# Attention block and quantised feed forward on eight cores: side jobs moved between engines, second-product pieces and channel tiles rescheduled

## The edit

In attention each step's TensorE work is issued in two halves: one score tile, half of the tile ahead, one product with V, and the same again. The row of maxima for the first head is copied by ScalarE instead of VectorE; ScalarE's reciprocal of the softmax sums is one 128-row exponential instead of two of 64 rows. The 28 sums of |w| are accumulated by GpSimd (max(w,0)*2, minus w, added up) in units 0 to 6.

In the feed forward the float32 buffer becomes a ring of 36 channel tiles (nine groups of four), so a new tile goes where an already older one lay. Of the quantising, 8 channel tiles of 32 are multiplied by VectorE into int16 and converted by ScalarE; the other 24 are multiplied and rounded by GpSimd. The scale comes from SBUF instead of PSUM. Absmax transposition and scale move into the first step of the next block. Each later step carries one piece of the second product; two pieces of block 2 move behind the last first product. The final norm goes to ScalarE for blocks 0 to 2, and the last half block is finished token tile by token tile, with its weights preloaded.

```diff
     def p2_free(self, e, k):
         if k >= 2:
             e.wait_ge(self.sem["p2_act"], k - 1)
-        if k - 2 in self.m_slots:
-            e.wait_ge(self.sem["m_dve"], self.m_slots[k - 2] + 1)
-
-    def pe_p1(self, e, g):
+    def pe_p1(self, e, g, h):
...
-        for g in range(16):
-            self.pe_p1(e, g)
-        self.pe_m(e, 0)
-        for g in range(16, LEAD):
-            self.pe_p1(e, g)
+        for g in range(LEAD):
+            self.pe_p1(e, g, 0)
+            self.pe_p1(e, g, 1)
+            if g == 15:
+                self.pe_m(e, 0)
         for g in range(NG + 3):
-            if g < NG:
-                self.pe_s2(e, g, 0)
-                self.pe_s2(e, g, 1)
+            for hp in range(2):
+                if g < NG:
+                    self.pe_s2(e, g, hp)
                 if g + LEAD < NG:
-                    self.pe_p1(e, g + LEAD)
-                if self.f_at(g):
-                    self.pe_f(e, g // 16 + 3, g % 16 - 9)
-                if self.m_at(g):
-                    self.pe_m(e, g // 16 + 1)
-                if self.w_at(g):
-                    self.pe_wsum(e)
-            for a in self.av_items(g):
-                self.pe_av(e, a)
+                    self.pe_p1(e, g + LEAD, hp)
+                for a in self.av_items(g):
+                    self.pe_av(e, a, hp)
+            if self.f_at(g):
+                self.pe_f(e, g // 16 + 3, g % 16 - 9)
+            if self.m_at(g):
+                self.pe_m(e, g // 16 + 1)
+            if self.w_at(g):
+                self.pe_wsum(e)
...
+        q = self.qmt(m, 0)
+        e.activation(self.qm[64:66, q:q + 512], self.p2(k)[64:66, :], AF.Copy)
...
-        if n:
-            e.wait_ge(s["nrm"], 2 * n - 1 + hp)
-        e.activation(self.lnt[c, :], self.av(hp)[c, :], AF.Ln).then_inc(s["ln"], 1)
-        e.wait_ge(s["ln"], 2 * n + hp + 1)
-        e.activation(self.rc[d, :], self.lnt[c, :], AF.Exp, scale=-1.0).then_inc(s["rc"], 1)
+        e.activation(self.lnt[d, :], self.av(hp)[c, :], AF.Ln).then_inc(s["ln"], 1)
+        if hp:
+            e.wait_ge(s["ln"], 2 * n + 2)
+            if n:
+                e.wait_ge(s["nrm"], 2 * n)
+            e.activation(self.rc[:, :], self.lnt[:, :], AF.Exp, scale=-1.0).then_inc(s["rc"], 1)
...
             n, i = g // 16, g % 16
-            if i == 14 and n + 1 < NP:
-                self.dve_mrow(e, n + 1)
+            if i == 4 and n:
+                self.dve_normalise(e, n - 1, 0)
+                self.dve_normalise(e, n - 1, 1)
             if g + LEAD in (24 * 16, 25 * 16):
                 self.dve_edge(e, (g + LEAD) // 16, 3, 160)
             if g + LEAD < NG:
                 self.dve_max(e, g + LEAD)
                 if (g + LEAD) % 16 == 15:
                     self.dve_m(e, (g + LEAD) // 16)
-            if i == 4 and n:
-                self.dve_normalise(e, n - 1, 0)
-                self.dve_normalise(e, n - 1, 1)
-            if i % 4 == 2 and w < 64 and n >= 1:
-                self.dve_abs(e, w)
-                w += 1
...
+            for j in range(4):
+                if w < 64:
+                    self.gp_abs(e, w)
+                    w += 1
+                if j == 2 and n + 3 < NP and n < W_PB:
+                    self.gp_rel_out(e, n + 3)
+                if j == 2 and n + 1 < NP and n < W_PB:
+                    self.gp_eband(e, n + 1)
...
+    def gp_abs(self, e, i):
+        s = self.sem
+        x = i - ABS_PROJ
+        w = self.wst[:, i % 2 * 1024: i % 2 * 1024 + 1024]
+        o = self.wab if x else self.wacc
+        e.wait_ge(s["w_in%d" % (i % 2)], 16 * (i // 2 + 1))
+        if x:
+            e.wait_ge(s["w_abs"], i)
+        e.tensor_scalar(o[:, :], w, 0.0, 2.0, ALU.max, ALU.mult).then_inc(s["w_pos"], 1)
+        e.wait_ge(s["w_pos"], 2 * x if x else 1)
+        if x == 0:
+            e.tensor_sub(o[:, :], o[:, :], w).then_inc(s["w_abs"], 1)
+            return
+        e.tensor_sub(o[:, :], o[:, :], w).then_inc(s["w_pos"], 1)
+        e.wait_ge(s["w_pos"], 2 * x + 1)
+        e.tensor_add(self.wacc[:, :], self.wacc[:, :], o[:, :]).then_inc(s["w_abs"], 1)
...
+        e.wait_ge(s["f1"], 4 * HC)
+        for i in range(4):
+            e.dma_start(out=self.w2l[:, i * 4096:(i + 1) * 4096],
+                        in_=self.w2q_d[:, (4 + i) * 4096:(5 + i) * 4096]).then_inc(s["w2l_in"], 16)
...
+    def hg(self, b, j):
+        g = (8 * b + j) % 9
+        return (self.h2, g * 2048) if g < 8 else (self.h2x, 0)
+    def hv(self, b, hc, c0, c1):
+        t, o = self.hg(b, hc // 4)
+        o += hc % 4 * 512
+        return t[:, o + c0:o + c1]
+    def gp_quant2(self, e, b, j):
+        s = self.sem
+        e.wait_ge(s["s2_sb"], b + 1)
+        if b:
+            e.wait_ge(s["f2"], 8 * (b - 1) + 4 + j + 1)
+        for i in range(4):
+            hc = 8 * j + 2 * i
+            k = 12 * b + 4 * (j - 1) + i
+            h = self.hv(b, hc, 0, 1024)
+            hr = h.rearrange("p (c t) -> p c t", t=512)
+            e.tensor_mul(hr, hr, bass.AP(self.s2c, 0, [[512, 128], [0, 2], [1, 512]])).then_inc(s["qpm"], 1)
+            e.wait_ge(s["qpm"], k + 1)
+            e.tensor_scalar(self.xq2[:, hc * 512:(hc + 2) * 512], h, RND_C, RND_C, ALU.add,
+                            ALU.subtract).then_inc(s["qp"], 2)
+    def gp_ffn(self, e):
+        for b in range(4):
+            for j in range(1, 4):
+                self.gp_quant2(e, b, j)
+    def act_scale2(self, e, b):
+        s = self.sem
+        e.wait_ge(s["s2_ps"], b + 1)
+        e.activation(self.s2c[:, :], self.psm[:, :], AF.Copy).then_inc(s["s2_sb"], 1)
...
+        if j == 0:
+            e.wait_ge(s["q"], 8 * (b + 1))
+        elif j < 4:
+            e.wait_ge(s["qp"], 24 * b + 8 * j)
...
+    def pe_f2_last(self, e):
+        s = self.sem
+        e.wait_ge(s["w2l_in"], 64)
+        for tl in range(4):
+            e.wait_ge(s["ev"], 24 + tl + 1)
+            for hc in range(HC):
+                m = e.matmul(self.f2bank(tl), self.xq2[:, hc * 512 + tl * 128: hc * 512 + tl * 128 + 128],
+                             self.w2l[:, hc * 512:hc * 512 + 512], start=(hc == 0), stop=(hc == HC - 1))
+            m.then_inc(s["f2"], 1)
...
+        for b in range(4):
             for j in range(8):
-                if b < 4:
-                    for c in range(4):
-                        self.pe_f1(e, b * HC + 4 * j + c)
-                if b:
-                    self.pe_f2(e, b - 1, j)
-            if b < 4:
-                self.pe_scale2(e, b)
+                self.pe_f1(e, b * HC + 4 * j)
+                self.pe_f1(e, b * HC + 4 * j + 1)
+                if b and j == 0:
+                    self.pe_amax(e, b - 1)
+                self.pe_f1(e, b * HC + 4 * j + 2)
+                self.pe_f1(e, b * HC + 4 * j + 3)
+                if b and j == 0:
+                    self.pe_scale2(e, b - 1)
+                    if b > 1:
+                        self.pe_f2(e, b - 2, 7)
+                if b and 1 <= j < (8 if b < 3 else 6):
+                    self.pe_f2(e, b - 1, j - 1)
+        self.pe_f2(e, 2, 5)
+        self.pe_f2(e, 2, 6)
+        self.pe_amax(e, 3)
+        self.pe_f2(e, 2, 7)
+        self.pe_scale2(e, 3)
+        for j in range(4):
+            self.pe_f2(e, 3, j)
+        self.pe_f2_last(e)
...
+        if b and 4 <= hc < 12:
+            e.wait_ge(s["qm"], 8 * (b - 1) + (hc - 4) // 2 * 2 + 2)
+        elif b and hc >= 12:
+            e.wait_ge(s["qp"], 24 * (b - 1) + (hc - 12) // 2 * 2 + 2)
+        elif b > 1:
+            e.wait_ge(s["qp"], 24 * (b - 1))
+        e.activation(self.hv(b, hc, 0, 512), self.f1bank(f), AF.Identity,
+                     bias=self.cb[:, hc:hc + 1], scale=self.cw[:, HC + hc:HC + hc + 1]).then_inc(s["id"], 1)
...
+    def act_quant2(self, e, b):
+        s = self.sem
         if b:
...
+            e.wait_ge(s["f2"], 8 * (b - 1) + 5)
+        for i in range(4):
+            k = 4 * b + i
+            e.wait_ge(s["qm"], 2 * k + 2)
+            e.activation(self.xq2[:, 2 * i * 512:(2 * i + 2) * 512], self.q16[:, k % 2 * 1024:k % 2 * 1024 + 1024],
+                         AF.Copy).then_inc(s["q"], 2)
...
                 for c in range(4):
                     self.act_ident(e, b * HC + 4 * j + c)
+                if b and j == 0:
+                    self.act_scale2(e, b - 1)
+                    self.act_quant2(e, b - 1)
                 if j:
                     self.act_silu(e, b, j - 1)
-                if b >= 2 and j == 1:
+                if b >= 2 and j == 2:
                     self.act_sd2(e, b - 2)
+                if b >= 2 and j == 4:
+                    self.act_norm2(e, b - 2)
             self.act_silu(e, b, 7)
-        for b in (2, 3):
-            self.act_sd2(e, b)
+        self.act_scale2(e, 3)
+        self.act_quant2(e, 3)
+        self.act_sd2(e, 2)
+        self.act_norm2(e, 2)
+        for tl in range(4):
+            self.act_sd2_last(e, tl)
...
+    def act_norm2(self, e, b):
+        s, n2 = self.sem, self.n2s
```

(138 more changed lines are left out.)

175 lines of the change are left out of this document (82 added, 93 removed).

## The program it belongs to

```python
# per core: x is (2048, 1024) float32; 16 heads of 64; relative positions clipped to +-32
Q, K, V = x @ Wq.T, x @ Wk.T, x @ Wv.T
scores = (Q K^T + Q rel_k[idx]) / 8                # (heads, 2048, 2048)
attn = softmax(scores)
ctx = attn V + attn rel_v[idx]
x = layernorm(x + ctx @ Wo.T + b_o)

# feed forward, ternary weights and 8-bit activations (127 / absmax of each token)
wq = clip(round(w / mean|w|), -1, 1) * mean|w|     # w1 (4096, 1024), w2 (1024, 4096)
h = act_quant(x) @ w1q.T
h = silu(depthwise_conv1d(h, 3 taps along tokens) + conv_b)
x = layernorm(x + act_quant(h) @ w2q.T)
```

## Baseline

| quantity | value |
|---|---|
| time, median of 3 runs | 2316.89 us (2314.83 to 2319.97) |
| profiled execution, span of its slowest core | 2311.2 us (cores 2291.4 to 2311.2) |
| busy share of the span: TensorE, VectorE, ScalarE, GpSimd | 73%, 67%, 43%, 21% |

### One profiled run, no edit

One profiled execution on the slowest core, in us unless ns is written; L12 is line 12 of the kernel. 1 busy time (PEld: TensorE's weight loads), 2 busy tenths in 40 slices (PEclk: granted clock), 3 DMA queues, 4 the chain that ended last, 5 costly groups with the idle time before them and its releaser, 6 DMA issues.

```text
span 2311.2 us, 30938 instructions; the slowest of 8 cores (2291.4 to 2311.2 us)
## 1 busy us (share of the span) xinstructions
PE 1692.9 (73%) x8304; PEld 760.0 (33%) x8450; DVE 1546.5 (67%) x2016; ACT 984.6 (43%) x1653; POOL 495.4 (21%) x495
## 2 busy tenths in 40 slices
PE   4399338678778888888888878653758867967856
PEld 2144103233333434444443433221323323423322
DVE  6034338677777777777777774587577778678772
ACT  0012216556567777777777766100332222312300
POOL 2000011111114655555555551221000000000000
PEclk9699759788789999999999998876878989978967
DMA  9848963556558778787878874644100102103121
GB/s 160 174 134 208 255 153 93 131 138 127 131 127 180 160 160 176 180 165 168 167 172 183 165 153 80 198 137 133 54 1 19 37 19 101 37 10 110 32 106 55
DMA packets 263500, 287.91 MB, mean 125 GB/s; under 512 B 168297, under 2 KB 213354, under 8 KB 262826
## 3 DMA queue, kind: packets, MB, share of 16 engines
q1 hardware_dynamic: 233258, 239.78, 41.4%
q0 software_dynamic: 30080, 46.15, 10.9%
HBM read 200.59 MB, written 76.09 MB: 120 GB/s over the span
## 4 chain that ended last, share of the span: by engine, by line
PE 46%; DVE 22%; issue 12%; DMA 8%; SPq 6%; ACT 6%; DVEq 1%; ACTq 0%; POOL 0%; POOLq 0%
PE pss L595 9%; PE pss L575 7%; PE pss L1187 6%; DMA wst<-w_in 5%; PE pss L1204 5%; PE psm L618 4%; PE psc L618 4%; DVE mxc L761 4%; PE pss L426 3%; DVE acc L1328 2%; ACT pt L693 2%; SPq L294 2%; PE psc L1204 2%; DVE h L1306 2%; PE pss L600 1%
## 5 line engine op out<-in xcount | busy, mean ns | idle before, releaser
L693 ACT ACTIVATE pt<-pss 128x512 bf16<-128x512 f32 x1024 | 563.6, 595 | 276.9 <-PE pss L595 163.0
L761 DVE TENSOR_REDUCE mxc<-pss 128x1 f32<-128x1024 f32 x512 | 618.4, 1217 | 68.7 <-PE pss L575 65.5
L595 PE MATMUL pss<-qm,kb 128*128 128x512 bf16 x976 | 364.1, 397 | 138.3 <-ACT pt L693 76.5
L575 PE MATMUL pss<-kb,qm 128*128 128x512 bf16 x988 | 330.7, 404 | 25.1 <-DVE mxc L761 23.2
L1187 PE MATMUL pss<-xqt,w1q 128*128 128x512 bf16 x995 | 257.4, 417 | 104.7 <-DVE h L1306 102.3
L1254 ACT ACTIVATE h<-pss,cb,cw 128x512 f32<-128x512 f32 x128 | 98.7, 777 | 418.8 <-PE pss L1187 360.1
L1204 PE MATMUL pss<-w2s,xq 128*128 128x512 fp8e4 x768 | 219.0, 396 | 21.6 <-DVE y L1376 13.0
L760 DVE COPY sraw<-pss 128x192 f32<-128x192 f32 (+1 forms) x288 | 95.2, 331 | 198.7 <-PE pss L580 101.4
L595 PEld LDWEIGHTS pss<-qm,kb 128*128 128x128 bf16 x1024 | 100.7, 100 | 343.6 <-issue 302.0
L618 PE MATMUL psm<-pt,vb 128*128 128x512 bf16 (+3 forms) x694 | 207.7, 346 | 5.5 <-DVE qt L801 4.5
L618 PE MATMUL psc<-pt,vb 128*128 128x512 bf16 (+2 forms) x687 | 206.2, 348 | 4.5 <-DVE qt L801 2.9
(11 more groups left out here) (159 smaller groups left out, 2209.7 us busy)
## 6 DMA issues: line engine op xcount, KB each, us to landing
wst<-w_in SPq DMA_DIRECT2D x128, 512.0 KB, 6.0
kb<-k_d SPq DMA_DIRECT2D x64, 256.0 KB, 4.1
w2s<-w2q_d SPq DMA_DIRECT2D x32, 512.0 KB, 3.6
f_d<-fbuf POOLq DMA_DIRECT2D x64, 192.0 KB, 4.2
cbuf<-f_d POOLq DMA_DIRECT2D x64, 192.0 KB, 3.8
u_d<-pw SPq DMA_DIRECT2D x64, 192.0 KB, 5.1
xr<-x_in SPq DMA_DIRECT2D x16, 512.0 KB, 3.7
x_d<-xr SPq DMA_DIRECT2D x16, 512.0 KB, 2.6
```

What stands on the lines that cost most here:

```text
L575: x = e.matmul(o[:, h * 512:h * 512 + 512], self.qm[:, q:q + 128], self.kb[:, self.kbt(m, hp) + c0:self.kbt(m, hp) + c0 + 512], start=True ...
L595: x = e.matmul(o, self.kb[:, kt:kt + 128], self.qm[:, q:q + 512], start=True, stop=not near)
L693: e.activation(self.pt[:, x % NPT * 512:x % NPT * 512 + 512], self.p2(k), AF.Exp).then_inc(s["p2_act"], 1)
L761: e.reduce_max(self.mxc[:, c:c + 1], self.pss[g % 2][:, :], axis=AX).then_inc(s["mx"], 1)
```

## A guess before measuring

VectorE was taken to hold attention's first units, and TensorE to bound middle feed forward blocks after the change. Savings of 55 + 30 + 75 + 3 + 10 = 173 us gave 2144 us, shaded to 2150 us, range 2095 to 2210.

## Measured

The edit saved 4.0% of the run time.

The changed kernel takes 2226.11 us (median of 4 runs, 2221.78 to 2228.83) against 2318.43 us before, a ratio of 0.9603 with a 95% interval of 0.9583 to 0.9622. That is 92 us faster, where 167 us had been forecast (2317 to 2150 us). The profiled execution has a span of 2226.0 us on its slowest core. Runs in the chip's slower state (one of the four before, at 2353.9 us) are left out of every ratio and of every time in the experiments; for the kernel with TensorE's step whole again that leaves two.

The account below looks back on a forecast made before the run.

Parts of the forecast that it names:

- 5 us for a sum of |w|: Attention's first units: a sum moved to GpSimd takes about 5 us, by its 1474 ns for 768 columns.
- 3.0 us for a multiplication with its rounding: Feed forward quantising: GpSimd needs 12 times about 3.0 us, 36 us a block.
- First units of attention: Attention's first eight units: GpSimd takes VectorE's sums of |w|, units come down to 32 to 34 us, 55 us saved.
- some 20 us a unit, which it has free: Attention's first units: the sums of |w| take GpSimd some 20 us a unit, time it has free.
- Halved step: Attention: halved order of TensorE's step spreads score tiles over ScalarE's time, 1 us a unit, 30 us saved.
- Blocks of the feed forward: Feed forward's middle blocks: VectorE relieved of quantising, TensorE bounds a block at 122 us, 25 saved three times, 75 us.
- hidden in the block's later steps: Feed forward blocks: GpSimd's 36 us of quantising is hidden behind the block's later steps.
- The tail: Kernel's end: GpSimd's 36 us covered by two pieces of block 2, last norm split, 10 us saved of 121.
- The way to slower: Blocks and tail: GpSimd's float32 passes twice as long beside VectorE's SBUF traffic, halved order costing; about 2355 us; slower 0.04.

## Review

### Why the prediction was right in direction, and wrong in GpSimd's prices

- **Why it is faster.** By stretches the changed kernel gains 52 us in attention and 49 us in blocks 1 to 3 of the feed forward, and loses 18 us in the tail; in all it takes 2226 us where the kernel before took 2317 to 2318 us, 92 us less by the ratio 0.9603. In attention TensorE's halved step brings about half: with the step issued whole again the kernel took 2247 us, 26 us more by the ratios. In the blocks 24 of 32 channel tiles are no longer quantised by VectorE in one stretch, and TensorE's wait for VectorE's convolutions fell from 75 to 22 us. That this shift brings the 49 us is read from the waits only; no run put the quantising back or took the edits of the feed forward apart. The clock is not the reason: it was granted at 0.89 to 0.93 in these blocks before and 0.91 to 0.93 after.
- **Main cause of the shortfall.** The forecast was 2150 us. It moved work to GpSimd at 5 us for a sum of |w| and 3.0 us for a multiplication with its rounding, which leaves about 1 us for a pass with two constants and 1.96 us for a pass over two tensors. The first is what other passes of the kernel before took (its ternary passes, 1.04 to 1.13 us), the second is 1474 ns for 768 columns scaled to 1024. In the changed kernel the passes take 3.63 us (max then mult; add then subtract) and 2.34 us. With only these passes replaced by ones that cost 1.04 to 1.16 us (min then max in the sums, which leaves out their factor 2 and so serves for measuring only; the rounding split into two passes) the kernel took 2132.6 us, under the forecast; in ratios to the kernel before, 0.9170 instead of 0.9603. The term that was mis-sized is therefore GpSimd's pass, by 2.6 us each, 28 times in attention and 48 times in the feed forward (the product of two tensors by another 0.4 us).
- **First units of attention: 55 us forecast, 14 us measured.** That VectorE's sums and their waits held these units fits the trace (40.6 us a unit against 32.0 us later, VectorE idle for 0.4 us ahead of its maxima), and with GpSimd's dear pass made cheap they did come down to 31.0 us each. The step that failed was "some 20 us a unit, which it has free": a sum costs GpSimd 8.3 us, not 5, and four sums with its other duties fill 39.4 us of a unit of 40 us, so it became the new limit, through the DMA it issues for the score bands. With the cheap pass alone the eight units fell from 310.8 to 247.8 us and the kernel took 2166.1 us.
- **Halved step: 1 us a unit forecast, 1.3 us measured.** With the step whole again the 23 late intervals took 733 us, against 702 us with the halved step (medians of the eight cores; on the slowest cores 732.5 and 709.8 us). This term was about right. Another 15 us in these intervals, from 748 us before, come from the other attention edits, of which the forecast had counted nothing.
- **Blocks of the feed forward: 75 us forecast, 49 us measured.** That GpSimd needs 36 us, "hidden in the block's later steps", was the step that failed: it needs 75 us, and the chain of work that ends last runs through all of it in each of the three blocks, with TensorE waiting 40 us for it in the three together. The blocks were to come to 122 us and took 139 us. With the rounding split into two cheap passes block 1 took 123 us, about the 122 us forecast, but blocks 2 and 3 took 137.5 us. There a limit stood that the forecast had not seen: the one buffer `y` must be normalised, stored and reloaded before the next block's first eviction. With the norm also one step earlier they took 124 and 123 us, and the kernel 2171.3 us instead of 2200.5 us.
- **The tail: 10 us saved forecast, 18 us lost.** 75 us of GpSimd stand between the last scale and the last pieces, not 36 us; VectorE had quantised the same in about 30 us (16 products of 1.21 us and 16 roundings of 0.68 us). Splitting the rounding gave 15 us back.
- **The way to slower** (GpSimd's passes twice as long because of VectorE's traffic) named the right engine and the wrong reason. Measured in the tail, behind all quantising and with VectorE at little work, the dear passes take 3.6 us too. Beside VectorE's products of two SBUF operands passes did get longer, but for two pairs a block only, some 2 us a block. The Trainium skill, GPSIMD Engine Reference, section 4.1 (Engine selection), says of GpSimd's element-wise work that with one input it runs at roughly line rate. Three pairs of operations agree (1.04 to 1.16 us for 1024 columns), four others and the single add and subtract do not (2.8 to 3.6 us), so the measurement decides. For two tensors the Trainium skill, GPSIMD Engine Reference, section 3.1 (Elementwise — side-by-side cycle accounting), gives 4497 ns for 2048 columns of an addition; half of that, 2.25 us, is an estimate for 1024 columns, and the trace's 2.34 us agrees.
- **Left open.** Between attention's last exponential and the first product 7 us were lost. They lie ahead of the last reciprocal of the softmax sums, while TensorE finishes its products with V (8 us before, 14 us after); from there to the first product both kernels take 166 us. No run was made for it. Why one pair of operations costs three times another is not shown either.

### What to carry to other kernels

Take the price of a pass on GpSimd from a row with the same operations in the same order, not from one that only has the same shape and form; where no such row exists, measure it before building on it. When work goes to an engine that was free, add up everything that engine does in one period, DMA issues too, and ask what waits for the last of it. When one limit of a loop is taken away, look for the buffer whose round trip comes next, as `y` was here: the gain may appear in one iteration and stop in those that also unload the one before.

### What the runs showed of the hardware

GpSimd's pass of one tensor with two constants costs 1.04 us for 128x1024 with mult then add or add then mult, 1.04 to 1.16 us with min then max, and 3.6 us with add then subtract, add then add, max then mult or mult then max. For add then subtract the output being bfloat16 or float32 does not change that. A single add takes 2.8 us and a single subtract 3.0 us, so a pass with one operation can cost more than one with two: adding C alone is dearer than multiplying by 1 and adding C (1.04 us). Rounding by two passes (mult 1 then add C, add -C then mult 1: 1.16 + 1.11 us in the kernel) is cheaper than by one (3.63 us).

GpSimd and VectorE slow each other where VectorE has two SBUF operands. GpSimd's passes of 1.04 us took 1.82 to 1.97 us beside VectorE's products of that kind, and its passes of 3.63 us took up to 4.57 us. The other way round, VectorE's addition of four columns takes 0.17 us by itself; while a product of GpSimd ran it took 1.42, 1.77 and 2.30 us in block 1 of the changed kernel, and each time ended 0.03 us after that product.
